# A four-layer attention and expert network run as one stream of attention steps, with the other work in slots

## What was changed

The stages and their blocks are gone. One block holds 64 attention steps, of which one follows on the other through all layers, and a list of jobs for each batch: output product, router, experts, and the next layer's projection. A job is cut into slots; a table of windows says between which steps the slots of a job are issued, and every engine walks through the same list.

```diff
+            SINGLE = [(b, g) for b in range(B) for g in range(G)]
+            PAIRED = [(2 * p + i, g) for p in range(B // 2) for g in range(G) for i in range(2)]
+            STEPS = [(l, b, g) for l in range(LAYERS)
+                     for b, g in (SINGLE if attentions[l]["kind"] == "causal" else PAIRED)]
...
+            JOBS = [[("project", 0, b)] for b in range(B)]
+            for l in range(LAYERS):
+                for b in range(B):
+                    JOBS.append([("finish", l, b), ("route", l, b), ("experts", l, b)]
+                                + [("project", l + 1, b)] * (l + 1 < LAYERS))
+            PHASES = [p for job in JOBS for p in job]
+            WINDOWS = [None, (0, 1.3), (1.3, 2.6), (2.6, 4), (4, 8), (8, 12), (12, 16), (16, 20),
+                       (23, 27), (27, 31), (31, 35), (35, 39), (39, 43), (43, 47), (47, 50), (50, 53),
+                       (53, 56.5), (56.5, 60), (60, 64), None]
```

PE, in a step (`ring_free` waits until one of three banks is free, which the first pass shares with all side work; the second pass has three banks, the values one, the side outputs one):

```diff
+                        for k, (u, x) in enumerate(units):
...
+                            if k + early < len(units):
+                                second_scores(n, *units[k + early])
+                            if more:
+                                first_scores(n + 1, range(issued, taken_by(n, k)))
+                                issued = ahead(n, k, max(issued, taken_by(n, k)))
+                            if p.full and not p.far[u]:
+                                lower_scores(n, u, x)
+                            if x == GH - 1:
+                                if u > 0:
+                                    values(n, u - 1)
...
+                            for i in range(advance[K0[n] + k]):
+                                next(slots)
```

In the decay layer the operands of the far tiles are float32 on 17 rows for each head, where they were bf16 parts on 97 rows. In the causal layers the maxima are taken head by head:

```diff
-                                nc.vector.tensor_reduce(mx[:, h::2, i, m], psum[:, base:base + 2, 0:width], AX.X,
-                                                        ALU.max).then_inc(m_taken.sem, 1)
+                                nc.vector.tensor_reduce(mx[:, hd, i, m:m + 1], src, AX.X, ALU.max).then_inc(m_taken.sem, 1)
```

In the experts, ACT makes the activation out of a hyperbolic tangent, POOL completes it and multiplies it by the token's weight, and the second products of all experts add up in one bank, which DVE adds to x once for each 512 tokens:

```diff
-                                    ins = nc.scalar.activation(h[:, d % 2, :], bank[H_BANKS[e % 2]][:], act_fn)
...
-                                    nc.vector.scalar_tensor_tensor(out=x_c[k], in0=bank[Y_BANKS[d % 2]][:, k * P:(k + 1) * P].unsqueeze(1),
-                                                                   scalar=weight[:, bass.ds(c * TPC + k, 1), e], in1=x_c[k],
-                                                                   op0=ALU.mult, op1=ALU.add).then_inc(added.sem, 1)
+                                    nc.scalar.activation(xh[q % 2], src, ACT.Copy, scale=0.5)
+                                    nc.scalar.activation(poly[q % 2], src, ACT.Tanh, scale=0.5).then_inc(up_taken.sem, 1)
...
+                            nc.gpsimd.tensor_scalar(poly[q % 2], poly[q % 2], 1.0, None, ALU.add).then_inc(ex_raised.sem, 1)
+                            raised[0] += 1
+                            pool.wait_ge(*ex_raised(raised[0]))
+                            nc.gpsimd.tensor_tensor(h[item % 2], poly[q % 2], xh[q % 2], ALU.mult).then_inc(ex_gated.sem, 1)
...
+                            nc.gpsimd.tensor_tensor(h[item % 2], h[item % 2], Wb[item % 3], ALU.mult).then_inc(ex_weighted.sem, 1)
```

More of the change, by code:

```diff
@@ L23 @@
 from contextlib import ExitStack
+import math
 fp32 = mybir.dt.float32
@@ L54, with __init__, key_tiles @@
 ROWX = TABX + 127
-FAR_TERMS = 6
-FAR_ROWS = FAR_TERMS * 2 * HD
+HEADS = (0, 2, 1, 3)
+GELU_C = (2.0 / math.pi) ** 0.5 * 8 * 0.044715
+GELU_K = 2.0 / (8 * 0.044715)
+class Plan:
+    def __init__(self, kind):
+        self.full, self.adds, self.causal = kind == "decay", kind == "sparse", kind == "causal"
+        tiles = [self.key_tiles(I) for I in range(T // CH)]
+        self.units = [(I, j, 0 if self.full else max(0, P * j - CH * I)) for I in range(T // CH) for j in tiles[I]]
+        self.U = len(self.units)
+        self.far = [self.full and j // TPC != I for I, j, q0 in self.units]
+        self.near = [(u, h) for u in range(self.U) for h in HEADS
+                     if not self.causal and not self.far[u] and not (self.adds and h == GH - 1)]
+        self.NB = len(self.near)
+        self.chunk_end = [u == self.U - 1 or self.units[u + 1][0] != self.units[u][0] for u in range(self.U)]
+        self.diagonal = [] if not self.causal else [u for u, (I, j, q0) in enumerate(self.units) if j >= TPC * I]
+        self.parts = [(h, i, m, min(CH, (T if self.full else P * (i + 1)) - CH * m))
+                      for i in range(TPB) for m in range(T // CH) if self.full or P * (i + 1) > CH * m for h in HEADS]
+        self.NP = len(self.parts)
+        self.UM = self.U - (1 if self.full else 2)
+    def key_tiles(self, I):
+        if self.full:
+            return [(j % 2 ^ I) * TPC + j // 2 for j in range(TPB)]
+        return [0] + [j for j in range(TPC * I, TPC * (I + 1)) if j] + list(range(1, TPC * I))
 class Signal:
@@ L334, in scalar_statistics @@
[L334 to L349, removed]
@@ new lines, in main @@
+                wT = stretch(9 * CH, T, rows=E + 1)
+                whole = [stretch(CH * i, CH) for i in range(2)]
+                rest = [stretch(2 * CH + CH * i, CH) for i in range(2)]
+                factor = stretch(4 * CH, 4 * CH).rearrange("p (k t) -> p k t", k=4)
+                gate_out = stretch(4 * CH, CH)
+                far_full = [stretch(8 * CH + CH * i, CH) for i in range(2)]
+                direct, partner = far_full
+                xn = stretch(10 * CH, CH).rearrange("p (n f) -> p n f", n=TPC)
@@ new lines, in main, with pw_total, wo_total, ew_total @@
+                wb_in = [sig(f"ex_token_weights{i}") for i in range(3)]
+                x_stored = sig("x_stored")
+                NONCE = 1 + 6 + 2
+                def pw_total(l):
+                    return 16 * sum(1 + 2 * attentions[m]["biased"] for m in range(l + 1))
+                def wo_total(l):
+                    return 16 * sum(1 + attentions[m]["out_biased"] for m in range(l + 1))
+                def ew_total(l):
+                    return 16 * sum(3 + 2 * (not ffns[m]["shared"]) for m in range(l + 1))
@@ new lines, in scaled_total, with product_number, rope_number, factor_total @@
+                def scaled_total(l):
+                    return sum(attentions[m]["biased"] + attentions[m]["gated"] for m in range(l + 1))
+                def product_number(l, b, c, k):
+                    n = [4 if a["rope"] else 2 for a in attentions]
+                    return sum(2 * B * m for m in n[:l]) + 2 * b * n[l] + c * n[l] + k
+                def rope_number(l, b, c, k):
+                    return product_number(l, b, c, k) - product_number(l, 0, 0, 0)
+                def factor_total(l, b, c):
+                    per = [G if a["kind"] == "decay" else int(a["rope"]) for a in attentions]
+                    return 16 * (sum(2 * B * m for m in per[:l]) + (2 * b + c + 1) * per[l])
@@ new lines, in far_products_before, with projections_before, projected, far_stores_before @@
+                def far_products_before(l, b, c):
+                    return sum((8 * B if m < l else 8 * b + 4 * c) for m in range(l + 1) if attentions[m]["kind"] == "decay")
+                def projections_before(f):
+                    return B + min(f, B * (LAYERS - 1))
+                def projected(f, of):
+                    return sum(min(B, max(0, f - B * (m - 1))) for m in range(1, LAYERS) if of(attentions[m]))
+                def far_stores_before(f):
+                    return 16 * G * 4 * projected(f, lambda a: a["kind"] == "decay")
@@ new lines, in gated_before, with gates_before, exps_total, polys_skipped @@
+                def gated_before(f):
+                    return projected(f, lambda a: a["gated"])
+                def gates_before(l):
+                    return 2 * B * sum(attentions[m]["gated"] for m in range(l))
+                def exps_total(l, b):
+                    return sum(B * (1 + ffns[m]["shared"]) for m in range(l)) + (b + 1) * (1 + ffns[l]["shared"])
+                def polys_skipped(l):
+                    return sum(2 * ups(m) * B for m in range(l) if ffns[m]["shared"])
@@ new lines, in heads_of, with first_pass_ends @@
+                def heads_of(ap):
+                    return ap.rearrange("p (g h d) -> p g h d", g=G, h=GH)
+                PRE = 3
+                def first_pass_ends(n):
+                    p, q = PLAN[n], PLAN[n + 1]
+                    load = [(CH - q0) * (3 if p.far[u] else 1) for u, (I, j, q0) in enumerate(p.units[:p.UM]) for x in range(GH)]
+                    slot_end, done = [], PRE
+                    for k in range(len(load)):
+                        due = sum(load[:k + 1]) * sum(s[3] for s in q.parts[PRE:]) / sum(load)
+                        while done < q.NP and sum(s[3] for s in q.parts[PRE:done + 1]) <= due + 1e-6:
+                            done += 1
+                        slot_end.append(done)
+                    assert done == q.NP
```

(35 more changed lines are left out.)

2111 lines of the change are left out of this document (1120 added, 991 removed).

## The computation

```python
x = x + attn_a0(_layernorm(x)); x = x + ffn0(_layernorm(x))   # causal softmax attention
x = x + attn_b0(_layernorm(x)); x = x + ffn0(_layernorm(x))   # all keys, scores times a decay by distance
x = x + attn_a1(_layernorm(x)); x = x + ffn1(_layernorm(x))   # 68 chosen offsets, plus a bias; gated output
x = x + attn_b1(_layernorm(x)); x = x + ffn1(_layernorm(x))   # causal, rotary embedding

# an attention, per batch and head
attn = softmax(q @ k.T / sqrt(8));  y = (attn @ v).reshape(T, 128) @ w_out + b_out
# ffn0: 8 experts, the best 2 of each token, weighted by their softmax probabilities
y_e = gelu(x @ w_in[e] + b_in[e]) @ w_out[e] + b_out[e];  y = sum_e p[:, e] * y_e
# ffn1: silu instead of gelu, no biases, and a ninth, shared expert
shared = sigmoid(x @ w_sg) * ((silu(x @ w_gate) * (x @ w_up)) @ w_down)
```

## Baseline

| | us |
|---|---|
| time, median of 3 runs | 4784.58 (4744.7 to 4834.88) |
| the profiled execution, its own time | 4781.32 |
| the profiled execution, its span | 4779.2 |
| PE busy | 3598.3 (75%) |
| DVE busy | 3136.1 (66%) |
| ACT busy | 2076.1 (43%) |
| POOL busy | 267.7 (6%) |
| mean granted TensorE clock | 0.796 of full speed |

### One profiled run, no edit

One profiled execution on the slowest core, in us unless ns is written; L12 is line 12 of the kernel. 1 busy time (PEld: TensorE's weight loads), 2 busy tenths in 40 slices (PEclk: granted clock), 3 DMA queues, 4 the chain that ended last, 5 costly groups with the idle time before them and its releaser, 6 DMA issues. The chain is left out here.

```text
span 4779.2 us, 64062 instructions
## 1 busy us (share of the span) xinstructions
PE 3598.3 (75%) x19485; PEld 1216.0 (25%) x19533; DVE 3136.1 (66%) x7977; ACT 2076.1 (43%) x4223; POOL 267.7 (6%) x346
## 2 busy tenths in 40 slices
PE   2588885923788988898868658888877747888767
PEld 1222222611111111111116412222215521222155
DVE  5566663555687778777835568888875546666454
ACT  2366663332244444444533424444442214666522
POOL 0011111011000000000000000000000011111100
PEclk9688885965588688878858868888887877888779
DMA  2211102945022111212020121111110021111010
GB/s 55 63 37 29 37 13 52 248 109 151 31 61 55 47 37 50 59 26 55 17 51 0 36 81 37 48 48 29 40 31 25 20 58 46 29 37 29 20 36 18
DMA packets 125692, 233.28 MB, mean 49 GB/s; under 512 B 27766, under 2 KB 78518, under 8 KB 122078
## 3 DMA queue, kind: packets, MB, share of 16 engines
q1 hardware_dynamic: 125424, 229.99, 18.3%
HBM read 168.79 MB, written 82.99 MB: 53 GB/s over the span
## 5 line engine op out<-in xcount | busy, mean ns | idle before, releaser
L986 ACT ACTIVATE Ex<-bank 128x512 f32<-128x512 f32 (+3 forms) x3328 | 1574.8, 525 | 1364.0 <-PE bank L904 648.0
L1015 DVE CUSTOM_DVE_ANT_0 waste<-bank,tab_m 128x512 bf16<-128x512 f32 (+3 forms) x1792 | 1054.6, 627 | 192.1 <-PE bank L846 151.5
L1009 DVE TENSOR_REDUCE mx<-bank 128x2 f32<-128x1024 f32 (+3 forms) x768 | 712.7, 956 | 386.1 <-PE bank L857 269.8
L874 PE MATMUL bank<-Ex,Vt 128*9 128x512 f32 (+3 forms) x6656 | 922.8, 633 | 14.3 <-ACT Ex L986 14.1
L1050 DVE TENSOR_TENSOR bank<-bank,tab_e 128x512 f32<-128x512 f32 (+1 forms) x1088 | 648.0, 623 | 285.6 <-PE bank L889 266.8
L846 PE MATMUL bank<-KA,QA 48*128 48x512 bf16 (+3 forms) x1792 | 672.3, 429 | 196.5 <-DVE mx L1015 124.5
L889 PE MATMUL bank<-QA,KA 49*128 49x512 bf16 (+4 forms) x2816 | 684.6, 392 | 145.7 <-ACT Ex L986 116.4
L1447 DVE SCALAR_TENSOR_TENSOR x_sb<-bank,weight,x_sb 128x128 f32 x1088 | 307.4, 344 | 273.4 <-PE bank L1363 271.6
L889 PEld LDWEIGHTS bank<-QA,KA 49*128 49x128 bf16 (+1 forms) x2816 | 171.8, 97 | 824.4 <-ACT Ex L986 635.8
L853 PE MATMUL bank<-KA,QA 48*128 48x512 bf16 (+3 forms) x1536 | 292.2, 383 | 118.3 <-DVE mx L1009 63.8
L356 PE MATMUL bank<-ident,xn 128*128 128x128 f32 x288 | 75.8, 415 | 353.5 <-DVE xn L344 347.7
(11 more groups left out here) (149 smaller groups left out, 2272.3 us busy)
## 6 DMA issues: line engine op xcount, KB each, us to landing
q_d<-split SPq DMA_DIRECT2D x128, 96.0 KB, 1.8
k_d<-split SPq DMA_DIRECT2D x128, 96.0 KB, 1.9
QA<-q_d SPq DMA_DIRECT2D x128, 96.0 KB
KA<-k_d SPq DMA_DIRECT2D x128, 96.0 KB
Vt<-V_sb SPq DMA_DIRECT2D x64, 144.0 KB
ol_d<-Ov SPq DMA_DIRECT2D x512, 18.0 KB
QA<-q_d SPq DMA_DIRECT2D x128, 64.0 KB
KA<-k_d SPq DMA_DIRECT2D x128, 64.0 KB
```

Of the source, the lines that this page charges most:

```text
L874: ins = nc.tensor.matmul(bank[O_BANK][32 * h:32 * h + VW, q0:CH], Vt[b][:, j, h * VW:(h + 1) * VW], Ex[:, u % 2, h, 0:CH - q0], start=firs ...
L986: nc.scalar.activation(Ex[:, u % 2, h, 0:CH - q0], score_bank(it, u, x)[:, 0:CH - q0], ACT.Exp).then_inc(exped.sem, 1)
L1009: nc.vector.tensor_reduce(mx[:, h::2, i, m], psum[:, base:base + 2, 0:width], AX.X, ALU.max).then_inc(m_taken.sem, 1)
L1015: nc.vector.tensor_tensor_reduce(out=waste[:, n % 2, 0:width], in0=bank[base][:, 0:width], in1=tab_m[g % 2][:, h, c0:c0 + width], scale=1. ...
```

## Expected

PE was taken to bound the kernel: about 3600 us busy plus 150 for float32 far products, divided by 0.9 for waiting, gives about 4170 us, plus some 30 us of idle outside. Predicted 4200 us, range 3900 to 4500.

## Timing with the edit

Change in run time: +55.7%.

The kernel after takes 7426.31 us (median of 4 runs, 7419.83 to 7431.78), the kernel before 4780.62 us beside it (4 runs, 4744.7 to 4834.88). The ratio is 1.557, with a 95% interval from 1.549 to 1.566.

The account below looks back on a forecast made before the run.

Parts of the forecast that it names:

- PE bounds the attention: Kernel before: in a decay-layer stretch PE is busy 524.68 of 600 us, DVE 464.20; exponentials stop between attentions.
- 240 us were to stay: Outside the attention stream: prologue about 70 us, one projection and first pass about 40, last batch's remaining work about 130.
- The tail: End of the kernel: the last batch's output, router and experts stay outside the attentions, about 130 us.
- the 110 us of the estimate: Start of the kernel, outside the attentions: prologue about 70 us, one projection and first pass about 40.
- The float32 far products add perhaps 150 us of PE: Far products, now float32: perhaps 150 us more PE work, on top of PE work that moves and does not vanish.
- about 3600 + 150 us: PE over the whole kernel: busy time of the moved work, about 3600 us, plus 150 for the float32 far products.
- A tenth of waiting: Inside the stream: a tenth is waiting, as engines work in order and late slots hold up tiles; 3750 / 0.9.
- DVE stays below PE: DVE over the kernel: loses 307.4 us of weighting, gains about 240 us (single-head maxima, gelu polynomial), stays below PE.
- The strongest rival: Expert tiles: POOL's three dependent instructions (4.4 us) pace 16 jobs of about 100 us; about 4900 us; slower: 0.07.
- The chance of 0.07 on a slower kernel: Whole kernel: slower by over 2% had chance 0.07, against 0.87 for faster by over 2% and 0.06 for within 2%.

## Afterwards

### Why the prediction was wrong

**The main cause of the measured outcome.** The stream of attention steps became more than twice as long as the attentions it replaces: 7019 us against 3050 us. The change did take away most of what lay outside (1729 us became 411), but it cost 3969 us inside. Two causes were shown by undoing them, each with an edit of its own.

The first is the far products of the decay layer. They became float32 on 17 rows for each head. The group takes 1016.8 us instead of 235.4, and in that layer PE's clock is granted at 0.53 of full speed, where it was 0.79. With the far products in bf16 and on all 128 rows the kernel took 6564 us, 862 us less. Each half of that edit gains alone: on 128 rows in float32 the clock of the layer was 0.76 and the kernel 570 us faster; in bf16 on 17 rows the clock stayed at 0.55 and the kernel was 676 us faster. The two overlap, and with both the clock of the layer was 0.65 and not back at 0.79.

The second is the filling ahead. PE put first-pass tiles of the next step into every free bank. It then stood at a bank that DVE frees only behind its work on the tile that PE had just made, with PE's next tile behind that wait, so PE and DVE took turns. Without it the kernel took 6645 us, 781 us less. 615 us of that came in the sparse layer (1867 to 1252 us), whose clock rose from 0.61 to 0.76.

With both undone the kernel took 5823 us. So 1603 of the 2646 us that the change cost are shown. About 1040 us are not settled. In that kernel PE is busy 4423 us at a clock of 0.729, against 3598 us at 0.796 before, and waits 1398 us against 1181. It carries out about as many products (19709 against 19485), so most of the 825 us of added busy time are longer products and not more of them: the second products of the experts take 327 ns on the mean, against 281 before. The share of turn-taking between PE and ACT, of the slots, and of the clock in this was not separated. Two edits that were to shorten the turns did not help: a fourth bank for the second pass, taken from the first pass in the kernel without the filling ahead, made it 171 us slower, and with another order of PE's products the kernel with both causes undone took 112 us more, at the edge of what single runs can tell.

**Step by step.**

- "PE bounds the attention", with the exponentials stopping for hundreds of us between attentions: right for the kernel before, where the rest was 1729 us. The pauses at the joins did go.
- Outside the stream 240 us were to stay: measured 411 us. The tail was sized well (136 us against 130), but the first exponential comes at 275 us, later than the 205 us of the kernel before and far later than the 110 us of the estimate.
- "The float32 far products add perhaps 150 us of PE": this is the first term that failed. The group grew by 781 us, about 2 us for each far tile, and it went with the lower clock for the whole layer. A tile had taken 0.39 us at full clock and 0.61 us at half clock in the trace before; two instructions of 1.0 us each at the lower level were not in the sum.
- PE would be busy for about 3600 + 150 us: it was 5834 us. The far products are 781 us of the difference. The estimate took every other product's duration over from the trace before, that is, at its clock of 0.796, while the clock was 0.623 after. The same expert products went from 281 to 374 ns and from 625 to 901 ns. A sum of busy time holds only at the clock at which its rows were read.
- A tenth of waiting would be left inside the stream: 21% of the whole span was waiting of PE, 1596 us. The turns of PE with DVE and with ACT were not looked for in the diff, though what makes them stands there: PE issues ahead into banks whose release DVE reaches only behind its work on PE's latest tile.
- That DVE stays below PE was right (3005 against 5834 us), though DVE lost only 131 us.
- The strongest rival, POOL's three dependent instructions for each tile as the pace: its size was about right (1.490 + 1.274 + 1.301 = 4.07 us for each tile against 4.4, 1106 us for the 272 tiles against 1200), but it was not the pace in the layers that grew most. In steps where POOL did nothing at all a decay step took 166 us and, with the side work gathered into lumps, a sparse step 90 to 96 us, where they took 76.5 and 47 before. The chance of 0.07 on a slower kernel rested on POOL; the two causes that were shown lie in PE's products and PE's order.

In decay steps without side work PE was busy 430 of 500 us, and the granted clock was 0.51. The Trainium skill, "TensorE: Matmul & The Clock Gate", section "Why this matters for your kernels", advises to keep TensorE busy continuously to get the full clock. The trace does not settle that, as PE was not busy without a break in either case, but the busy share did not decide the level here: with the same instructions on 128 rows PE was busy 321 of 402 us, a smaller share, and the clock was 0.74. The same section says that a single matmul of 32 rows takes the time of one of 128; the trace agrees as far as it goes, with 0.60 us for 17 rows and 0.61 us for 128 rows in bf16 on the same columns, each the longer of the two lengths that such a product shows, so fewer rows saved nothing.

### What to carry to other kernels

Before moving work inside a stream, compare what a step of the stream costs by itself in its new form, and look at the granted clock of that stretch: here the steps without any side work had already grown from 76 to 166 us. Don't price PE's work by durations read at another clock, and count a float32 product on few rows by its instructions, not by its rows. Where engines work in order and share a ring of banks, work issued early can be a wait moved forward: if its bank comes free only behind the newest tile, the next tile waits with it, and so does the engine that needs that tile.

### What the runs showed of the hardware that was not expected

With PE busy at 86% for 500 us, the granted clock stayed at 0.51 in steps whose far products (32 tiles of 2.07 us, 66 of PE's 143 us for each step) used 17 rows; with the same instructions on 128 rows the same steps ran at 0.74, with PE busy at 80%. With one bf16 instruction in place of the two in float32, the layer had 0.55 on 17 rows and 0.65 on 128.

A product of 17 rows in bf16 was no shorter than one of 49 rows (both 0.60 us for 512 columns, one behind the other).

A two-input product of POOL on 128 x 512 float32 took 1274 to 1301 ns, and a one-input addition of a constant 1490 ns, longer than with two inputs.
